# Four tiles turned by plain transposes, their token sums taken by VectorE: a modulated, quantised FFN on one core

## The chip, the cores and the metric

One Trainium2 chip, one core. The metric is the device time of one execution in microseconds (us). The engines are TensorE (PE; PEld is its weight load), VectorE (DVE), ScalarE (ACT), GpSimd (POOL) and SyncE (SP, which here only issues DMAs).

## What is computed

x has 16 samples ("tiles" below) of 128 tokens by 256 features; cond has 16 rows of 128. With W3, b3, W2, b2 and the FFN weights w1 (1024x256) and w2 (256x1024):

```
q_emb = relu(cond @ W3 + b3)                              # one row of 256 for each sample
xx    = (n * x + sum of x over the n = 128 tokens) * q_emb
y     = relu(xx @ W2 + b2)
h     = gelu(quant8(y) @ ternary(w1).T)                   # bitlinear
out   = x + quant8(h) @ ternary(w2).T
```

quant8 scales each token's row by 127 over its largest absolute value and rounds; ternary scales a whole weight by the mean of its absolute values, rounds and clips to -1..1. Note the n * x + sum term: it is a product over tokens with a matrix that has n + 1 on its diagonal and 1 elsewhere.

## The kernel before, in words

Tiles go in pairs p (U = 2, tiles 2p and 2p + 1, called u = 0, 1). The order of each engine's work is written out by hand as a list of calls at the end of that engine's block (SyncE from L195, GpSimd L281, ScalarE L393, VectorE L558, TensorE L755). An engine takes its list strictly in order and waits on counting semaphores, so an instruction that waits holds up all that stand behind it.

One pair runs like this. TensorE's turn_x(p, u) (L644 to 653) multiplies x with the matrix `mix` in float32, for each of two 128x128 blocks; this turns the block (features on partitions) and does n * x + sum at once. ScalarE's scaled_x (L318 to 327) evicts the two blocks from PSUM with the factor q. TensorE's y_product (L655 to 664) multiplies with W2 in float32. VectorE's y_largest (L477 to 488) adds the bias row, which stands on all partitions as `cb2`, takes the row maximum and writes y; y_scale takes a reciprocal. GpSimd's y_integers (L246 to 259) makes the integers in three instructions, SyncE's turn_y transposes them by DMA. Then per tile t: h_product (L680 to 697, after the pair's turn_y and after gelu(t - 2)), gelu on ScalarE (L334), g_largest and g_scale on VectorE, g_integers on GpSimd, turn_g by DMA (the last four tiles by TensorE), o_product on TensorE (L710) and output on VectorE (L527), and a store.

Beside this the two weights are made ternary. For weight n, ScalarE and VectorE each sum the absolute values of one half (w_abs, L329 and L494), TensorE's w_total(n) adds over partitions (L670), VectorE's w_scale(n) makes the mean and its inverse (L499), GpSimd rounds two halves (w_rounded, L261), VectorE clips them (w_clipped, L509), SyncE transposes them by DMA (turn_w1, turn_w2). h_product(0) waits for both halves of w1 and for the mean of both weights (L683 to 686).

The bias row b2 reaches all partitions by a TensorE product of a column of ones with the row (spread_cb2, L666) into PSUM and a copy by VectorE (cb2_kept, L473). TensorE's list begins with warm-up products, turn_cond, turn_x(0, 0), q_product, spread_cb2, turn_x(0, 1), turn_x(1, *), then y_product(0, *), which waits for the load of W2 (cond_W2; ScalarE's queue, L315).

Of the kernel before, what the change touches and what calls it, by code (L numbers as in the profile page):

```python
# [5 lines left out]
def adaln_bit_ffn_kernel(  # L6
# [12 lines left out]
    fp32 = mybir.dt.float32  # L19
# [3 lines left out]
    ALU = mybir.AluOpType  # L23
# [17 lines left out]
    U = 2  # L41
# [4 lines left out]
    LAST = (B - 1) % G_SLOTS  # L46
    WARM_UP = 7
# [4 lines left out]
    with ctx:  # L52
        def sb(name, shape, dt):
            return ctx.enter_context(nc.sbuf_tensor(name, shape, dt))

        def sem(name):
            return ctx.enter_context(nc.semaphore(name))
# [23 lines left out]
        q = sb("q", [P, B, C], fp32)  # L81
        w_rows = sb("w_rows", [P, 2, 2], fp32)
# [33 lines left out]
        cb2_ps = banks[:, 2, 0:D]  # L116
# [11 lines left out]
        def o_ps(t):  # L128
# [9 lines left out]
        condT_ps_ok, condT_ok, q_ps_ok, q_ok, cb2_ps_ok, cb2_ok = (  # L138
            sem(n) for n in ("condT_ps_ok", "condT_ok", "q_ps_ok", "q_ok", "cb2_ps_ok", "cb2_ok"))
# [3 lines left out]
        xT_ps_ok, xxT_ok = sem("xT_ps_ok"), sem("xxT_ok")  # L143
        y_ps_ok, y_ok = sem("y_ps_ok"), sem("y_ok")
# [24 lines left out]
        def _(sp):  # L169
# [36 lines left out]
            turn_y(0)  # L206
            turn_w1(0)
            turn_w1(1)
            turn_y(1)
            turn_y(2)  # L210
            turn_w2(0)
            turn_w2(1)
            turn_y(3)
            turn_y(4)
            turn_g(0)
# [3 lines left out]
            turn_y(5)  # L219
            turn_g(4)  # L220
            turn_g(5)
            turn_y(6)
            turn_g(6)
            turn_y(7)
            turn_g(7)
# [12 lines left out]
        def _(pool):  # L238
# [5 lines left out]
                                    base=0, pattern=[[-1, P]], channel_multiplier=1).then_inc(mix_ok, 1)  # L244

# [34 lines left out]

            y_integers(0)  # L281
            w_rounded(0, 0, w1_f, w1_i)
            w_rounded(0, 1, w1_f, w1_i)
            y_integers(1)
            y_integers(2)
            w_rounded(1, 0, w2_f, w2_i)
            w_rounded(1, 1, w2_f, w2_i)
            y_integers(3)
            y_integers(4)
            g_integers(0)  # L290
# [3 lines left out]
            y_integers(5)  # L294
            g_integers(4)
            g_integers(5)
            y_integers(6)
            g_integers(6)
            y_integers(7)
            g_integers(7)  # L300
# [10 lines left out]
        def _(act):  # L311
# [6 lines left out]
            def scaled_x(p, u):  # L318
                act.wait_ge(xT_ps_ok, U * p + 1 if u == 0 and X_BANK[p][0] != X_BANK[p][1] else U * (p + 1))
                if p == 0:  # L320
                    act.wait_ge(q_ok, C)
                if p >= XT_SLOTS:
                    act.wait_ge(y_ps_ok, U * (p - XT_SLOTS) + u + 1)
                for c in range(C):
                    last = nc.scalar.activation(xxT[:, p % XT_SLOTS, u, c, :], xT_ps[p][u][:, c, :], ACT.Copy,  # L325
                                                scale=q[:, U * p + u, c:c + 1])
                last.then_inc(xxT_ok, 1)
# [70 lines left out]
            scaled_x(2, 0)  # L398
            w_abs(0, w1_f)
            scaled_x(2, 1)  # L400
            scale_of_h(0)
            scaled_x(3, 0)
            scaled_x(3, 1)
            w_abs(1, w2_f)
            scaled_x(4, 0)
            scaled_x(4, 1)
            scaled_x(5, 0)
            scaled_x(5, 1)
            scale_of_h(1)
            scale_of_h(2)  # L410
            scale_of_h(3)
            scaled_x(6, 0)
            gelu(0)
            gelu(1)
            scaled_x(6, 1)
            gelu(2)
            gelu(3)
            w2_row_sums(0)
            gelu(4)
            gelu(5)  # L420
            w2_row_sums(1)
            scale_of_o(1)
            w2_diagonal()
            gelu(6)
            gelu(7)
            scaled_x(7, 0)
            scaled_x(7, 1)
            scale_of_h(4)
            store_pair(1)
            scale_of_h(5)  # L430
            scale_of_h(6)
            gelu(8)
            scale_of_o(3)
            scale_of_o(5)
            scale_of_h(7)
            gelu(9)
            store_pair(3)
            scale_of_o(7)
            gelu(10)
            gelu(11)  # L440
            scale_of_o(9)
            gelu(12)
            gelu(13)
            scale_of_o(11)
            gelu(14)
            scale_of_o(13)
            last_gelu()
            turned_g(12)
            turned_g(13)
            turned_g(14)  # L450
            scale_of_o(14)
# [5 lines left out]
        def _(dve):  # L457
# [102 lines left out]
            cb2_kept()  # L560
            y_largest(0)
            y_scale(0)
            w_abs(0, w1_f)
            w_scale(0)
            y_largest(1)
            y_scale(1)
            w_clipped(0, 0, w1_i, w1_q)
            w_clipped(0, 1, w1_i, w1_q)
            y_largest(2)
            y_scale(2)  # L570
            w_abs(1, w2_f)
            y_largest(3)
            w_scale(1)
            y_scale(3)
            y_largest(4)
            y_scale(4)
            w_clipped(1, 0, w2_i, w2_q)
# [7 lines left out]
            y_largest(5)  # L585
            g_largest(4)
            y_scale(5)
            g_largest(5)
            y_largest(6)
            g_scale(5)  # L590
            output(0)
            g_largest(6)
            output(1)
            y_scale(6)
            g_largest(7)
            g_scale(7)
            y_largest(7)
            output(2)
            y_scale(7)
            g_largest(8)  # L600
            output(3)
            g_largest(9)
            g_scale(9)
            output(4)
            g_largest(10)
            output(5)
            g_largest(11)
# [12 lines left out]
            last_g_scale()  # L620
            last_g_integers()
            output(11)
            output(12)
            last_turned_g()
            output(13)
# [4 lines left out]
        def _(pe):  # L630
# [13 lines left out]
            def turn_x(p, u):  # L644
                for n, (a, b) in enumerate(X_LOADS):
                    if u == 0 and a == U * p:
                        pe.wait_ge(x_in[n], 16)
                if u == 0 and tiles_before(p):
                    pe.wait_ge(xxT_ok, tiles_before(p))
                for c in range(C):  # L650
                    last = nc.tensor.matmul(xT_ps[p][u][:, c, :], x_sb[:, U * p + u, c * P:(c + 1) * P],  # L651
                                            mix[:, :], start=True, stop=True)
                last.then_inc(xT_ps_ok, 1)
# [108 lines left out]
            spread_cb2()  # L762
# [10 lines left out]
            w_total(0)  # L773
            turn_x(3, 0)
            turn_x(3, 1)
            y_product(2, 1)
# [7 lines left out]
            w_total(1)  # L784
            y_product(4, 1)
            turn_x(6, 0)
            turn_x(6, 1)
            h_product(0)
            h_product(1)
            y_product(5, 0)  # L790
            h_product(2)
            h_product(3)
            y_product(5, 1)
            turn_x(7, 0)
            h_product(4)
            turn_x(7, 1)
            h_product(5)
            y_product(6, 0)
            h_product(6)
            y_product(6, 1)  # L800
            h_product(7)
            o_product(0)
            o_product(1)
            h_product(8)
            y_product(7, 0)
            y_product(7, 1)
            o_product(2)
# [4 lines left out]
            h_product(11)  # L812
            o_product(5)
            h_product(12)
            h_product(13)
            o_product(6)
            h_product(14)
            o_product(7)
# [3 lines left out]
            turn_g(12)  # L822
            turn_g(13)
            o_product(10)
            turn_g(14)
            o_product(11)
            o_product(12)
            last_turn_g(0)
            last_turn_g(1)
            o_product(13)  # L830
# [26 lines left out]
```

## Time and profile before

| | us |
|---|---|
| median of two runs | 65.23 (63.62 and 66.84) |
| the profiled execution | 63.82 |
| its span in the trace | 61.9 |
| TensorE busy | 57.9 (94%) |
| VectorE busy | 44.6 (72%) |
| ScalarE busy | 39.2 (63%) |
| GpSimd busy | 37.4 (60%) |

The span is the part of the execution that the trace covers; 1.9 us lie around it. Busy shares are averages over the whole span. The mean granted TensorE clock is 0.999 of full.

### The profile page before, as it was taken

The page shows a single profiled execution, that of the slowest core. Times are in us where ns is not written, and L with a number is a line of the kernel's source. Part 1 is how long each engine was busy: PE and PEld are TensorE (multiplying, and loading weights), DVE is VectorE, ACT ScalarE, POOL GpSimd, SP SyncE. Part 2 cuts the span into 40 slices and gives each one's busy share as a digit, 9 for nine tenths or more (in the row PEclk, how much of TensorE's full clock was granted, in tenths as well). Part 3 has the DMA queues.
Part 4 walks back from the last instruction along what each step waited for, and adds up shares of the span by engine and source line. Part 5 has one row for each costly group of instructions (what it writes and reads, how often), then busy time and mean ns, then how long its engine had stood idle before and what let it go on. Part 6 is the DMA issues. An engine that isn't in the chain of part 4 may idle for free.

```text
span 61.9 us, 1219 instructions
## 1 busy us (share of the span) xinstructions
PE 57.9 (94%) x382; PEld 43.4 (70%) x382; DVE 44.6 (72%) x112; ACT 39.2 (63%) x81; POOL 37.4 (60%) x51
## 2 busy tenths in 40 slices
PE   5999889999999999999999999999999999999920
PEld 1347679897898956586775878657756779989800
DVE  0215004917499699999999999989999998896530
ACT  0253470947819649999899949548868791993000
POOL 5100000637999899989798788987937689451000
PEclk9999999999999999999999999999999999999999
DMA  0697999999988640996598969499989999197172
GB/s 0 177 244 242 314 355 392 395 376 349 210 155 158 121 85 0 170 183 122 116 181 175 214 121 96 120 302 262 225 119 201 192 186 176 42 341 251 54 255 85
DMA packets 27356, 12.02 MB, mean 194 GB/s; under 512 B 21571, under 2 KB 27094, under 8 KB 27350
## 3 DMA queue, kind: packets, MB, share of 16 engines
q1 hardware_dynamic: 26212, 10.88, 76.9%
q10 hardware_dynamic: 1138, 1.06, 6.2%
q8 instruction: 3, 0.05, 0.4%
q14 instruction: 3, 0.02, 0.1%
HBM read 4.60 MB, written 2.10 MB: 108 GB/s over the span
## 4 chain that ended last, share of the span: by engine, by line
PE 83%; DMA 9%; ACTq 2%; DVE 1%; issue 0%
PE banks L662 23%; PE banks L721 23%; PE banks L693 22%; DMA cw<-in_L_cond_W_dram 9%; PE banks L651 9%; PE banks L734 2%; PE banks L714 2%; ACTq L314 1%; DVE x_sb L530 1%; ACTq L313 1%; PE banks L747 1%; ACTq L312 1%; PE banks L677 0%
## 5 line engine op out<-in xcount | busy, mean ns | idle before, releaser
L272 POOL TENSOR_SCALAR gq<-g,g_inv 128x1024 f16<-128x1024 f32 x15 | 16.8, 1123 | 3.8 <-DVE g_inv L525 2.9
L516 DVE TENSOR_REDUCE g_max<-g 128x1 f32<-128x1024 f32 x15 | 17.8, 1207 | 0.0
L340 ACT ACTIVATE g<-banks,h_scale 128x1024 f32<-128x1024 f32 x15 | 16.2, 1108 | 2.5 <-PE banks L693 2.5
L662 PE MATMUL banks<-cw,xxT 128*128 128x256 f32 x64 | 15.9, 384 | 0.3 <-DMA cw<-in_L_cond_W_dram 0.3
L721 PE MATMUL banks<-w2T,gqT 128*128 128x256 bf16 x128 | 16.0, 273 | 0.0
L693 PE MATMUL banks<-w1T,yqT 128*128 128x512 bf16 x64 | 15.9, 379 | 0.0
L253 POOL TENSOR_SCALAR y_i<-y,y_inv 128x256 int8<-128x256 f32 x16 | 8.8, 565 | 10.0 <-DVE y_inv L492 9.6
L325 ACT ACTIVATE xxT<-banks,q 128x128 f32<-128x128 f32 x32 | 9.4, 372 | 7.5 <-PE banks L651 5.8
L721 PEld LDWEIGHTS banks<-w2T,gqT 128*128 128x128 f16 x128 | 12.3, 98 | 2.5 <-DMA gqT<-gq 0.5
L662 PEld LDWEIGHTS banks<-cw,xxT 128*128 128x128 f32 x64 | 11.7, 190 | 2.7 <-DMA cw<-in_L_cond_W_dram 0.5
L693 PEld LDWEIGHTS banks<-w1T,yqT 128*128 128x128 bf16 x64 | 6.3, 98 | 5.1 <-issue 0.2
L530 DVE SCALAR_TENSOR_TENSOR x_sb<-banks,o_scale,x_sb 128x256 f32<-128x256 f32 x16 | 7.7, 482 | 2.4 <-PE banks L721 2.2
L486 DVE CUSTOM_DVE_ANT_0 y<-banks,cb 128x256 f32<-128x256 f32 x16 | 6.1, 420 | 4.5 <-PE banks L662 4.5
L651 PE MATMUL banks<-mix,x_sb 128*128 128x128 f32 x64 | 9.0, 281 | 0.2 <-DMA x_sb<-in_x_dram 0.2
L651 PEld LDWEIGHTS banks<-mix,x_sb 128*128 128x128 f32 x64 | 8.2, 191 | 1.1 <-DMA x_sb<-in_x_dram 0.4
L264 POOL TENSOR_SCALAR w_i<-w_f,w_inv 128x1024 int8<-128x1024 f32 x4 | 5.0, 1255 | 1.5 <-DVE w_inv L507 1.4
L259 POOL TENSOR_SCALAR yq<-y_i 128x512 bf16<-128x512 int8 x8 | 4.9, 614 | 0.7
L512 DVE TENSOR_SCALAR w_q<-w_i 128x1024 bf16<-128x1024 int8 x4 | 3.4, 880 | 1.3 <-POOL w_i L264 1.3
L753 PE MATMUL banks<-const-bfloat16-1.0 128*128 128x512 bf16 x7 | 3.1, 627 | 0.8 <-PEq L846 0.8
L385 ACT ACTIVATE gqT<-banks 128x1024 f16<-128x1024 f16 x3 | 2.9, 1022 | 1.5 <-PE banks L734 1.5
L357 ACT ACTIVATE h_scale<-y_step,w_mean 128x2 f32<-128x2 f32 x8 | 2.1, 313 | 1.9 <-DVE w_mean L504 0.9
L714 PE MATMUL banks<-w_diag,base_h 128*128 128x256 f16 x12 | 3.3, 273 | 0.0
(50 smaller groups left out, 37.3 us busy)
## 6 DMA issues: line engine op xcount, KB each, us to landing
w_f<-in_L_ffn_w_dram SPq DMA_DIRECT2D x2, 1024.0 KB, 9.0
out_dram<-x_sb SPq DMA_DIRECT2D x5, 256.0 KB, 2.5
x_sb<-in_x_dram SPq DMA_DIRECT2D x4, 256.0 KB, 5.1
x_sb<-in_x_dram SPq DMA_DIRECT2D x2, 512.0 KB, 10.8
out_dram<-x_sb ACTq DMA_DIRECT2D x2, 256.0 KB, 3.7
cw<-in_L_cond_W_dram ACTq DMA_DIRECT2D x1, 256.0 KB, 5.7
gqT<-gq SPq DMA_TRANSPOSE x12, 3.4
cw<-in_L_cond_W_dram ACTq DMA_DIRECT2D x1, 128.0 KB, 2.8
```

The costliest lines, as they stand in the source:

```text
L253: last = nc.gpsimd.tensor_scalar(y_i[:, s, u, :], y[:, p % Y_SLOTS, u, :], y_inv[:, t:t + 1], QMAX, ALU.mult, ALU.mult)
L264: nc.gpsimd.tensor_scalar(w_i[:, at], w_f[:, at], w_inv[:, n:n + 1], 1.0, ALU.mult, ALU.mult).then_inc(w_i_ok, 1)
L272: nc.gpsimd.tensor_scalar(gq[:, s, :], g[:, s, :], g_inv[:, t:t + 1], G_BASE, ALU.mult, ALU.add).then_inc(gq_ok, 1)
L325: last = nc.scalar.activation(xxT[:, p % XT_SLOTS, u, c, :], xT_ps[p][u][:, c, :], ACT.Copy, scale=q[:, U * p + u, c:c + 1])
L340: nc.scalar.activation(g[:, s, :], h_ps[t % 2].rearrange("p b n -> p (b n)"), ACT.Gelu_apprx_tanh, scale=h_scale[:, t:t + 1]).then_inc(g_o ...
L486: nc.vector.tensor_tensor_reduce(out=y[:, s, u, :], in0=y_ps[p][:, u, :], in1=cb2[:, :], scale=1.0 / QMAX, scalar=EPS / QMAX, op0=ALU.add, ...
L516: nc.vector.tensor_reduce(g_max[:, t:t + 1], g[:, t % G_SLOTS, :], AX.X, ALU.max, apply_absolute_value=True).then_inc(g_max_ok, 1)
L530: nc.vector.scalar_tensor_tensor(out=x_sb[:, t, :], in0=o_ps(t), scalar=o_scale[:, t:t + 1], in1=x_sb[:, t, :], op0=ALU.mult, op1=ALU.add) ...
L651: last = nc.tensor.matmul(xT_ps[p][u][:, c, :], x_sb[:, U * p + u, c * P:(c + 1) * P], mix[:, :], start=True, stop=True)
L662: last = nc.tensor.matmul(y_ps[p][:, u, :], xxT[:, p % XT_SLOTS, u, c, :], cw2[:, c, :], start=c == 0, stop=c == C - 1)
L693: last = nc.tensor.matmul(h_ps[t % 2][:, n, :], yqT[:, p, (t % U) * C + c, :], w1T[:, n * KH:(n + 1) * KH, c, :], start=c == 0, stop=c == ...
L721: last = nc.tensor.matmul(o_ps(t), gqT[:, s, k, :], w2T[:, :, k, :], start=t >= TURNED_BY_PE and k == 0, stop=k == K - 1)
```

## The change

For the pairs in SUMMED = 1, 2 (tiles 2 to 5) turn_x becomes a plain float32 transpose with the identity as the moving operand. VectorE's x_summed reduces the turned blocks over tokens, out of PSUM (one reduction of 128x512 for a pair), and multiplies the four sums with q; ScalarE's eviction of these pairs is Identity with scale n * q (q_n, made once by VectorE) and the product as its bias, and waits for both. The bias row is spread by GpSimd's partition_broadcast, the first call of its list, straight into `cb2`; the TensorE product and VectorE's copy are gone. All five lists are re-ordered.

```
+    SUMMED = range(1, 3)
...
 turn_x:
+                    if p in SUMMED:
+                        last = nc.tensor.transpose(xT_ps[p][u][:, c, :], x_sb[:, U * p + u, c * P:(c + 1) * P], ident[:, :])
+                    else:
+                        last = nc.tensor.matmul(xT_ps[p][u][:, c, :], x_sb[:, U * p + u, c * P:(c + 1) * P],
+                                                mix[:, :], start=True, stop=True)
 scaled_x:
+                t = U * p + u
+                if p in SUMMED:
+                    act.wait_ge(q_n_ok, 1)
+                    act.wait_ge(x_bias_ok, p - SUMMED.start + 1)
                 for c in range(C):
+                    if p in SUMMED:
+                        last = nc.scalar.activation(xxT[:, p % XT_SLOTS, u, c, :], xT_ps[p][u][:, c, :], ACT.Identity,
+                                                    scale=q_n[:, t, c:c + 1], bias=x_bias[:, t, c:c + 1])
...
 GpSimd:
+            def cb2_spread():
+                pool.wait_ge(cb2_in, 16)
+                nc.gpsimd.partition_broadcast(cb2[:, :], cb2_row[:, :]).then_inc(cb2_ok, 1)
 VectorE:
-            def cb2_kept():
-                dve.wait_ge(cb2_ps_ok, 1)
-                nc.vector.tensor_copy(cb2[:, :], cb2_ps).then_inc(cb2_ok, 1)
+            def q_times_n():
+                dve.wait_ge(q_ok, C)
+                nc.vector.tensor_scalar(q_n[:, :, :], q[:, :, :], float(N), None, ALU.mult).then_inc(q_n_ok, 1)
+
+            def x_summed(p):
+                dve.wait_ge(xT_ps_ok, U * (p + 1))
+                nc.vector.tensor_reduce(x_sum[:, U * p:U * (p + 1), :].rearrange("p u c -> p (u c)"),
+                                        banks[:, X_BANK[p][0], :].rearrange("p (k n) -> p k n", n=N), AX.X,
+                                        ALU.add).then_inc(x_sum_ok, 1)
+                dve.wait_ge(q_ok, C)
+                dve.wait_ge(x_sum_ok, p - SUMMED.start + 1)
+                nc.vector.tensor_tensor(out=x_bias[:, U * p:U * (p + 1), :], in0=x_sum[:, U * p:U * (p + 1), :],
+                                        in1=q[:, U * p:U * (p + 1), :], op=ALU.mult).then_inc(x_bias_ok, 1)
 TensorE:
-            def spread_cb2():
-                pe.wait_ge(cb2_in, 16)
-                nc.tensor.matmul(cb2_ps, ones[0:1, :], cb2_row[:, :], start=True, stop=True).then_inc(cb2_ps_ok, 1)
 h_product(0):
-                    pe.wait_ge(cb2_ok, 1)
```

The new lists, as far as the first tiles go and where they differ (the later parts keep the pattern):

```
TensorE   turn_cond, turn_x(0,0), q_product, turn_x(0,1), turn_x(1,0), turn_x(1,1), y(0,0), y(0,1),
          turn_x(2,0), turn_x(2,1), y(1,0), y(1,1), y(2,0), turn_x(3,0), turn_x(3,1), w_total(0), y(2,1),
          y(3,0), y(3,1), turn_x(4,*), turn_x(5,*), y(4,0), w_total(1), turn_x(6,0), y(4,1), turn_x(6,1),
          y(5,0), y(5,1), h(0), h(1), turn_x(7,0), h(2), h(3), turn_x(7,1), h(4), y(6,0), y(6,1), h(5), h(6),
          y(7,0), y(7,1), o(0), h(7), h(8), o(1), o(2), h(9), ... turn_g(14), o(11), o(12), o(13), last_turn_g, o(14), o(15)
VectorE   turned_cond, q_kept, q_times_n, x_summed(1), y_largest(0), x_summed(2), y_scale(0), y_largest(1),
          y_scale(1), w_abs(0), w_scale(0), y_largest(2), w_clipped(0,0), w_clipped(0,1), y_scale(2), w_abs(1),
          w_scale(1), y_largest(3), y_scale(3), y_largest(4), w_clipped(1,0), y_largest(5), y_scale(4),
          y_scale(5), w_clipped(1,1), g_largest(0), ...
ScalarE   scaled_x(0,*), scaled_x(1,*), scaled_x(2,0), scaled_x(2,1), w_abs(0), scaled_x(3,*), scale_of_h(0),
          w_abs(1), scaled_x(4,*), scale_of_h(1), scaled_x(5,0), scale_of_h(2), scaled_x(5,1), scaled_x(6,*),
          scale_of_h(3), w2_row_sums(0), gelu(0), gelu(1), gelu(2), gelu(3), scaled_x(7,0), gelu(4), ...
GpSimd    cb2_spread, y_integers(0), y_integers(1), w_rounded(0,0), w_rounded(0,1), y_integers(2),
          w_rounded(1,0), y_integers(3), w_rounded(1,1), y_integers(4), y_integers(5), g_integers(0), ...
SyncE     ..., turn_y(0), turn_y(1), turn_w1(0), turn_w1(1), turn_y(2), turn_y(3), turn_w2(0), turn_w2(1),
          turn_y(4), turn_y(5), turn_g(0), ...
```

## Rows read from the trace of the kernel before

**Rows 1.** The page's part 1: busy us (share of the span) and instructions.

```profile
PE 57.9 (94%) x382; PEld 43.4 (70%) x382; DVE 44.6 (72%) x112; ACT 39.2 (63%) x81; POOL 37.4 (60%) x51
```

**Rows 2.** The chain that ended last: start us, us, what, instructions.

```profile
2.29 5.71 DMA cw<-in_L_cond_W_dram
8.04 1.99 PE banks L662 x8
10.04 0.89 PE banks L651 x8
10.93 2.59 PE banks L662 x12
...
24.78 1.73 PE banks L693 x8
...
51.98 0.89 PE banks L734 x16
...
59.26 0.48 DVE x_sb L530
```

**Rows 3.** Stretches: busy us (instructions) of each engine, granted clock, DMA share, GB/s.

```profile
12.00:16.00 4.00, 4.00 (x25) 3.40 (x24) 2.13 (x10) 2.77 (x10) 2.50 (x4) 1.00 1.07 360
...
52.00:56.00 4.00, 4.00 (x51) 3.69 (x49) 3.48 (x9) 3.27 (x5) 2.19 (x3) 1.00 0.64 196
```

**Rows 4.** Timeline, 0 to 16 us: start us, us, engine, what [idle before].

```profile
9.87 1.05 PE L651 MATMUL banks<-mix,x_sb 128*128 128x128 f32 x8
10.19 0.42 DVE L486 CUSTOM_DVE_ANT_0 y<-banks,cb 128x256 f32<-128x256 f32 x1 [4.03 <-PE banks L662]
...
10.77 2.76 PE L662 MATMUL banks<-cw,xxT 128*128 128x256 f32 x12
...
11.09 1.20 DVE L496 TENSOR_REDUCE w_rows<-w_f 128x1 f32<-128x1024 f32 x1
11.27 0.94 POOL L253 TENSOR_SCALAR y_i<-y,y_inv 128x256 int8<-128x256 f32 x2 [9.55 <-DVE y_inv L492]
...
12.29 0.61 POOL L259 TENSOR_SCALAR yq<-y_i 128x512 bf16<-128x512 int8 x1
...
12.52 0.62 ACT L325 ACTIVATE xxT<-banks,q 128x128 f32<-128x128 f32 x2
...
13.36 0.28 PE L677 MATMUL banks<-w_rows,const-float32-1.0 128*128 128x2 f32 x2
...
14.06 0.16 DVE L507 RECIPROCAL w_inv<-w_mean 128x1 f32<-128x1 f32 x1
...
14.32 2.75 POOL L264 TENSOR_SCALAR w_i<-w_f,w_inv 128x1024 int8<-128x1024 f32 x2 [1.41 <-DVE w_inv L507]
...
14.47 1.86 PE L662 MATMUL banks<-cw,xxT 128*128 128x256 f32 x7
```

**Rows 5.** Timeline, 16 to 36 us, same columns.

```profile
17.10 0.69 DVE L512 TENSOR_SCALAR w_q<-w_i 128x1024 bf16<-128x1024 int8 x1 [0.94 <-POOL w_i L264]
...
20.05 0.28 PE L677 MATMUL banks<-w_rows,const-float32-1.0 128*128 128x2 f32 x2
...
23.09 2.12 ACT L340 ACTIVATE g<-banks,h_scale 128x1024 f32<-128x1024 f32 x2 [0.24 <-PE banks L693]
...
27.20 0.61 PE L651 MATMUL banks<-mix,x_sb 128*128 128x128 f32 x4
```

**Rows 6.** Groups by line and form: busy us, mean ns of one, idle before.

```profile
L316 ACT ACT_TABLE_LOAD x1 | 1.3, 1283 | 2.7 <-issue 2.7
...
L535 DVE TENSOR_REDUCE half_max<-g 128x1 f32<-128x512 f32 x1 | 0.7, 675 | 0.0
...
L633 PE MATMUL banks<-ident,cond_sb 18*128 18x18 f32 x1 | 0.2, 232 | 0.0
```

**Rows 7.** DMA issues: us from issue to landing last.

```profile
w1T<-w_q SPq DMA_TRANSPOSE x2, 3.1
```

**Rows 8.** Instructions that read the bias row: ns min/median/max, first and last start.

```profile
L668 PE MATMUL banks<-cb_row,const-float32-1.0 x2: 374/426/478, 5.0 to 5.3; 1*128 1x256 f32 x2
```

More of the change, by code:

```diff
@@ L81, in adaln_bit_ffn_kernel @@
         q = sb("q", [P, B, C], fp32)
+        q_n = sb("q_n", [P, B, C], fp32)
+        x_sum = sb("x_sum", [P, B, C], fp32)
+        x_bias = sb("x_bias", [P, B, C], fp32)
         w_rows = sb("w_rows", [P, 2, 2], fp32)
@@ L206, in _ @@
             turn_y(0)
+            turn_y(1)
             turn_w1(0)
             turn_w1(1)
-            turn_y(1)
             turn_y(2)
+            turn_y(3)
             turn_w2(0)
             turn_w2(1)
-            turn_y(3)
             turn_y(4)
+            turn_y(5)
             turn_g(0)
@@ L218, in _ @@
             turn_g(3)
-            turn_y(5)
+            turn_y(6)
             turn_g(4)
             turn_g(5)
-            turn_y(6)
             turn_g(6)
+            turn_g(7)
             turn_y(7)
-            turn_g(7)
             turn_g(8)
@@ L293, in _ @@
             g_integers(3)
[L294 removed]
+            y_integers(6)
             g_integers(4)
             g_integers(5)
[L297 removed]
             g_integers(6)
+            g_integers(7)
             y_integers(7)
[L300 removed]
             g_integers(8)
@@ L398, in _ @@
             scaled_x(2, 0)
+            scaled_x(2, 1)
             w_abs(0, w1_f)
-            scaled_x(2, 1)
-            scale_of_h(0)
             scaled_x(3, 0)
             scaled_x(3, 1)
+            scale_of_h(0)
             w_abs(1, w2_f)
@@ L406, in _ @@
             scaled_x(4, 1)
+            scale_of_h(1)
             scaled_x(5, 0)
+            scale_of_h(2)
             scaled_x(5, 1)
-            scale_of_h(1)
-            scale_of_h(2)
+            scaled_x(6, 0)
+            scaled_x(6, 1)
             scale_of_h(3)
-            scaled_x(6, 0)
+            w2_row_sums(0)
             gelu(0)
             gelu(1)
-            scaled_x(6, 1)
             gelu(2)
             gelu(3)
-            w2_row_sums(0)
+            scaled_x(7, 0)
             gelu(4)
+            scale_of_h(4)
+            w2_row_sums(1)
+            scaled_x(7, 1)
             gelu(5)
-            w2_row_sums(1)
+            w2_diagonal()
             scale_of_o(1)
-            w2_diagonal()
+            scale_of_h(5)
             gelu(6)
             gelu(7)
[L426 to L431, printed above, removed]
             gelu(8)
             scale_of_o(3)
+            store_pair(1)
             scale_of_o(5)
-            scale_of_h(7)
             gelu(9)
             store_pair(3)
+            gelu(10)
+            scale_of_h(6)
+            scale_of_h(7)
+            gelu(11)
+            gelu(12)
             scale_of_o(7)
-            gelu(10)
-            gelu(11)
             scale_of_o(9)
-            gelu(12)
             gelu(13)
+            gelu(14)
+            last_gelu()
             scale_of_o(11)
-            gelu(14)
+            turned_g(12)
             scale_of_o(13)
-            last_gelu()
-            turned_g(12)
+            scale_of_o(14)
             turned_g(13)
             turned_g(14)
-            scale_of_o(14)
             scale_of_o(15)
@@ L559, in _ @@
             q_kept()
-            cb2_kept()
+            q_times_n()
+            x_summed(1)
             y_largest(0)
+            x_summed(2)
             y_scale(0)
+            y_largest(1)
+            y_scale(1)
             w_abs(0, w1_f)
             w_scale(0)
-            y_largest(1)
-            y_scale(1)
+            y_largest(2)
             w_clipped(0, 0, w1_i, w1_q)
             w_clipped(0, 1, w1_i, w1_q)
-            y_largest(2)
             y_scale(2)
             w_abs(1, w2_f)
+            w_scale(1)
             y_largest(3)
-            w_scale(1)
             y_scale(3)
             y_largest(4)
+            w_clipped(1, 0, w2_i, w2_q)
+            y_largest(5)
             y_scale(4)
-            w_clipped(1, 0, w2_i, w2_q)
+            y_scale(5)
             w_clipped(1, 1, w2_i, w2_q)
@@ L584, in _ @@
             g_scale(3)
-            y_largest(5)
+            y_largest(6)
             g_largest(4)
-            y_scale(5)
+            y_scale(6)
             g_largest(5)
-            y_largest(6)
+            y_largest(7)
+            output(0)
             g_scale(5)
-            output(0)
             g_largest(6)
+            g_largest(7)
             output(1)
-            y_scale(6)
-            g_largest(7)
             g_scale(7)
-            y_largest(7)
             output(2)
-            y_scale(7)
             g_largest(8)
             output(3)
+            y_scale(7)
             g_largest(9)
+            output(4)
             g_scale(9)
-            output(4)
             g_largest(10)
+            g_largest(11)
             output(5)
-            g_largest(11)
             g_scale(11)
@@ L620, in _ @@
             last_g_scale()
+            output(11)
             last_g_integers()
-            output(11)
             output(12)
+            output(13)
             last_turned_g()
-            output(13)
             output(14)
@@ L772, in _ @@
             y_product(2, 0)
-            w_total(0)
             turn_x(3, 0)
             turn_x(3, 1)
+            w_total(0)
             y_product(2, 1)
@@ L784, in _ @@
             w_total(1)
+            turn_x(6, 0)
             y_product(4, 1)
-            turn_x(6, 0)
             turn_x(6, 1)
+            y_product(5, 0)
+            y_product(5, 1)
             h_product(0)
             h_product(1)
-            y_product(5, 0)
+            turn_x(7, 0)
             h_product(2)
             h_product(3)
-            y_product(5, 1)
-            turn_x(7, 0)
+            turn_x(7, 1)
             h_product(4)
-            turn_x(7, 1)
+            y_product(6, 0)
+            y_product(6, 1)
             h_product(5)
-            y_product(6, 0)
             h_product(6)
[L800 to L804, printed above, removed]
             y_product(7, 0)
             y_product(7, 1)
+            o_product(0)
+            h_product(7)
+            h_product(8)
+            o_product(1)
             o_product(2)
@@ L812, in _ @@
             h_product(11)
+            h_product(12)
             o_product(5)
-            h_product(12)
             h_product(13)
             o_product(6)
+            o_product(7)
             h_product(14)
-            o_product(7)
             h_product(15)
@@ L822, in _ @@
             turn_g(12)
+            o_product(10)
             turn_g(13)
-            o_product(10)
             turn_g(14)
@@ L827, in _ @@
             o_product(12)
+            o_product(13)
             last_turn_g(0)
             last_turn_g(1)
-            o_product(13)
             o_product(14)
```

20 lines of the change are left out of this document (10 added, 10 removed).

## The prediction

> **What bounds the kernel now.** I read four views, in this order. The page's summary first: TensorE is busy 57.9 of 61.9 us, VectorE 44.6 [rows 1]. A share alone proves little, so next the chain that ended last, in order of time. It has one wait at its head, 5.71 us for the load of cond_W2; from 8.04 us it is TensorE's own work, piece after piece, until VectorE's last output at 59.26 [rows 2]. The reader is to see that nothing but TensorE stands in it for 51 us. The stretch view agrees: from 12 to 16 us TensorE is busy 4.00 of 4.00 at the full granted clock, from 52 to 56 too, while VectorE moves from 2.13 to 3.48 [rows 3]. Then I laid the timeline of the first 24 us beside the written orders, since what is changed lies there [rows 4, 5]. So a gain can only be TensorE work that leaves the chain behind 8.04, or one of TensorE's few small waits there; a loss is any new wait of TensorE.
>
> Times below are starts in the timeline. Three steps of y_product hold TensorE 2.59 us and two of h_product 1.73, so one of either 0.865; turn_x takes 0.89 for a pair, 8 instructions of 0.111 [rows 2].
>
> **The transposes.** In pairs 1 and 2 a float32 product of two instructions for each 128x128 block becomes one transpose. Pair 1 is turned before 8.04, where TensorE waits for the weights anyway: worth nothing. Pair 2 starts at 9.87 and lies on the chain [rows 4]. No float32 128x128 transpose is in the trace; the small one of cond is a single instruction [rows 6], where a product has two. The nearest rows in size: float16 transposes at 0.056 each (16 in 0.89 us), the float32 products at 0.111 an instruction, 0.222 a block [rows 2]. I take 0.11 a block, as one instruction is left of two: 4 blocks in 0.45, a cut of 0.45 us; the ends are 0.22 in all (cut 0.67) and 0.89 (cut 0).
>
> The float16 transposes of the tail ran in a stretch at granted clock 1.00, the 2.4 GHz level, right behind matmuls [rows 2, 3]. The Trainium skill ("TensorE: Matmul & The Clock Gate", Part 4) reports some 275 ns for a transpose inside a kernel, and that the clock gate does not count transposes as work. By that page pair 2 would take 1.1 us and the sum below would be some 0.15 us higher; the trace has a fifth of it, so the trace decides.
>
> **What the cut meets.** y_product(2, 0) now needs a longer path. VectorE starts y_largest(0) at 10.19, when y_product(0, 1) is out, and is free for an operation that does not hang on it 0.70 later, at 10.89 [rows 4]; x_summed(2) stands behind it in the new order, though its transposes are out by about 10.5. Its reduction of 128x512 out of PSUM is not in the trace; the nearest row is 0.675 for 128x512 out of SBUF, the bounds are 0.42 (y_largest's pass over 256 columns of PSUM) and 1.20 (a reduction of twice as much) [rows 4, 6]. I take 0.675, the same size. With the small product (0.16, as VectorE's other small operations [rows 4]) and two hand-overs of 0.04, x_bias is there at 11.80. ScalarE's two evictions take 0.62 [rows 4]; Identity with a bias has no row, and I take it like the Copy (a table load at 1.28 [rows 6] would be the upper end, nothing the lower). So y_product(2, 0) starts at about 12.55. Before, two steps behind 10.77 brought it to 12.50 [rows 4]. TensorE reaches it at 9.87 + 0.45 + 1.73 = 12.05 and stands 0.5 us: the whole cut is given back, at any speed of the transposes from 0 to 0.67. A reduction at its bounds would move the start to 12.30 or 13.05.
>
> **w_total(0).** It needs both halves of the weight's absolute sum. VectorE: y_product(1, 1) is out at 12.2, y_largest(1) and y_scale(1) take 12.25 to 13.15 (0.90 from 10.19 to 11.09 before), w_abs(0) 1.20 more, to 14.35 [rows 4]. ScalarE's half, behind scaled_x(2, 1), is through near 13.9. TensorE has done y_product(2, 0) and turn_x(3) by 12.55 + 0.87 + 0.89 = 14.31, and takes w_total(0) at 14.45 where before it stood at 13.36 [rows 4]. y_product(2, 1) follows at 14.58, 0.11 later than before (14.47 in the timeline). The weight's scale, though, is now 1.1 us later, and what hangs on it is next.
>
> **w_total(1).** w_inv(0) was there at 14.22, 0.86 behind w_total(0) [rows 4]; now at 15.31. GpSimd has finished y_integers(0) and (1), which stand ahead of the rounding now, at about 15.2 (from 12.0, 1.6 us each as 0.94 and 0.61 [rows 4]), so that move costs nothing by 0.1. w_rounded(0) takes 2.75 for both halves [rows 4], to 18.16; the last w_clipped 0.69 [rows 5], to 18.9; y_scale(2) and w_abs(1) of 1.20 stand behind it on VectorE, until 20.1. TensorE does y_product(2, 1), (3, 0), (3, 1), turn_x(4), turn_x(5) and y_product(4, 0) from 14.58 in 5.25 us, to about 19.85, and would wait for w_total(1) until 20.25. Before it stood at 20.05 [rows 5]. New lag: 0.2.
>
> **From there to the end.** turn_x(6), y_product(4, 1), (5, 0), (5, 1), h_product(0) and (1) end at 25.6; before, the same work in its other order was done by 27.20 with h_product(2) and (3) besides [rows 5], so at 25.47 without them. SyncE's queue: turn_y(1) passes the two w1 transposes, but its input is ready at 15.2 and theirs at 17.3 and 18.9, so they wait for VectorE; w1T lands 3.1 later [rows 7], at 22.0, and h_product(0) is only due at 23.9. turn_y(3) passes turn_w2, which o_product(0) needs at 34: nothing. Next to be late is ScalarE: h_product(2) and (3) need the two gelus, 2.12 for both [rows 5], that begin at 24.95, since y_product(5) was moved ahead of them: 0.1 more. Pursued by the same durations the later orders keep their feeds (the last turn_g stands one step further back, 0.88 us of room), and the lag of 0.25 reaches the end. Moves with one answer, at nothing: scale_of_h, row sums, stores, outputs; TensorE's backlog of eight o_products behind h_product(15) covers them, and an output later by more than one o_product would show.
>
> **The bias row.** Removed: two TensorE instructions (0.43 each, at 5.0) [rows 8] and VectorE's copy behind them, both before 8.04: worth nothing. Added: a GpSimd broadcast to 128x256, not in the trace; the nearest rows are 0.47 for 128x256 (two in 0.94) and, as upper end, 1.38 for 128x1024 (two in 2.75) [rows 4]. I take the first, as the size is the same. The row had landed by 5.0 [rows 8], GpSimd sits idle for 9.55 us up to 11.27 [rows 4], and y_largest(0) wants it at 10.19: hidden. Were that cover gone, y_largest(0), x_summed(2) and TensorE behind them would move one for one, and y_integers too.
>
> **Sum.** Cut -0.45, wait at y_product(2, 0) +0.50, weight totals +0.15 (0.06 up to 14.58, the rest at w_total(1)), gelu +0.1, together +0.30; less 0.05 for small waits of before that are not repeated: +0.25. The profiled execution took 63.82 (span 61.9 and 1.9 around it), so 64.1 us. The two runs shown are 63.62 and 66.84, median 65.23; the sum goes by the profiled one, which agrees with the faster. Own range of this case 63.5 to 64.7.
>
> **Rivals.** (1) The cut comes through: if the sums come half a microsecond sooner, TensorE keeps 0.45, and of its present small waits (from 14.47 to 20.05, 5.58 us for the steps that make 5.25 [rows 4, 5]) 0.3 go: 63.1. For it: those waits are there; against: y_largest(0) stands ahead of the sum in VectorE's order. (2) The other side: GpSimd is not back in time. The decisive point is y_integers(0) at 12.0, with 0.2 of room. If this first broadcast must fetch code, and GpSimd fetch its former code again for the arithmetic, each fetch goes through DMA queues that moved 256 KB in 5.71 us in that stretch [rows 2]: 1.72 (where its idle time begins) + 5.71 + 0.47 + 5.71 = 13.6, 1.6 late. The rounding, w_clipped, w_abs(1) and w_total(1) follow, and TensorE waits 1.4 longer at that one place: 65.5. If a fetch costs as little as ScalarE's table load, 1.28 [rows 6], both fit and the rival is nothing. For it: nothing in this trace uses such an operation, so nothing shows that its code lies ready; against: 9.55 us of idle time to hide it.
>
> The Trainium skill ("GPSIMD Engine Reference", 2.1 Instruction dispatch) puts the first call of a freshly loaded GpSimd kernel at about 6 us. By that, an estimate from the page, two would end at 14.2 and the time would be 66.1; no row here shows one.
>
> (3) The reduction costs 1.20: y_product(2, 0) at 13.05 and w_total(0) behind it, 64.6. That the transposes are no quicker than the products, so that the change does not do what it says, would leave 64.1, since y_product(2, 0) waits for the sum anyway.
>
> **Chances.** Forecast 0.44, (1) 0.14, (2) 0.36, (3) 0.06. About 2% (1.28 us) is what a measurement of this kernel can tell from no change: below 62.54 or above 65.10. Faster takes 0.06, the lower part of (1); slower 0.33 of (2), 0.02 of the forecast's spread and 0.01 of (3), 0.36; the rest, 0.58, is within. The range 63.0 to 66.6 leaves out the lower part of (1) and about 0.10 of (2), fetches still longer or in turn with the waits.
>
> **What would show it.** Right: TensorE idle about 0.5 us ahead of y_product(2, 0), released by ScalarE, and ScalarE by x_bias; w_total(0) near 14.4 and w_total(1) near 20.2; the broadcast over before 10 us; h_product(0) near 23.9. Wrong: y_integers(0) much later than 12.0 (rival 2), no wait at y_product(2, 0) (rival 1), a reduction near 1.2 (rival 3), an added table load, or a wait in the part behind 26 us, which I worked out with least care.

## The result, and the profile after

The changed kernel takes 74.45 us (median of 11 runs, 73.99 to 75.77), the kernel before 65.21 (10 runs, 63.08 to 66.95). The ratio is 1.1695, 95% interval 1.1619 to 1.1771: slower by 17%. The profiled execution took 75.1 us. Executions of one kernel differ by some per cent, and the ratios compare only those within 1.5% of each kernel's fastest; in the traces of only_sums, sum_first, broadcast_unused and spread_by_pe_again the first y_products take about twice their time (3.62 to 3.78 us for 8 instructions in place of 1.99), so only the durations named are read from these. The page of the changed kernel, busy time, the clock line of its 40 slices and the chain by engine:

```profile
span 73.2 us, 1213 instructions
...
PE 59.9 (82%) x372; PEld 44.5 (61%) x372; DVE 45.4 (62%) x116; ACT 39.5 (54%) x81; POOL 36.9 (50%) x52
...
PEclk9999999999999555556999999999999999999999
...
PE 69%; issue 19%; DMA 3%; DVE 3%; ACTq 1%; POOL 1%; ACT 1%; DVEq 0%
```

Against [rows 1] TensorE has gained 2 us of busy time, though its list became shorter, and its share fell from 94% to 82%. The chain, which was TensorE from end to end [rows 2], now holds 19% of "issue": time in which an engine waited for nothing that the profile shows. The timeline of GpSimd says where (last, what ended its idle time):

```profile
1.68 0.29 POOL L247 TENSOR_SCALAR_AFFINE_SELECT mix<-const-float32-1.0 128x128 f32<-128x128 f32 x1
11.28 0.55 POOL L252 PARTITION_BROADCAST cb<-cb_row  x1 [9.30 <-issue]
19.83 0.94 POOL L261 TENSOR_SCALAR y_i<-y,y_inv 128x256 int8<-128x256 f32 x2 [8.00 <-issue]
```

Before, GpSimd's 9.55 us of idle time ended with VectorE's y_inv [rows 4]. Now 9.30 us end with nothing named, the broadcast takes 0.55, and 8.00 us more go by before y_integers(0), whose input VectorE had ready at 13.6. The instructions by line show what the sequencer put there, a configuration of GpSimd ahead of the broadcast and another ahead of the first arithmetic:

```profile
L252 POOLq MODIFY_POOL_CONFIG  x2: 13/13/13, 1.9 to 2.0; - x2
...
L261 POOLq MODIFY_POOL_CONFIG  x2: 129/129/129, 11.8 to 11.8; - x2
```

What passes in the two idle stretches is not recorded; "change of code" is the name for them below. A configuration alone does not make one: two stand ahead of the first affine select of the kernel before as well, at 1.1, and GpSimd waits 0.2 us there. The bias row itself lands at 3.84 us, as the chain shows, so of the 9.30 us up to 1.86 may be a wait for the row, and 7.44 are not:

```profile
1.67 2.17 DMA cb_row<-in_L_cond_b_dram
3.84 7.44 issue
```

The chain in order of time (start us, us, what) and stretches of 2 us show what TensorE had of it. In the stretches the third column from the right is the granted clock:

```profile
21.17 1.02 PE banks L695 x4
22.19 5.64 issue
27.83 0.56 PE banks L706 x2
28.39 1.06 PE banks L684 x4
29.45 1.71 PE banks L695 x4
...
34.98 1.73 PE banks L721 x8
```

```profile
22.00:24.00 2.00, 0.19 (x1) 0.00 (x0) 0.00 (x0) 0.86 (x4) 1.82 (x3) 1.00 0.29 66
24.00:26.00 2.00, 0.00 (x0) 0.00 (x0) 1.66 (x2) 0.00 (x0) 1.40 (x2) 0.54 0.29 66
...
28.00:30.00 2.00, 2.00 (x8) 1.91 (x9) 1.38 (x8) 0.00 (x0) 1.28 (x2) 0.50 1.66 170
...
36.00:38.00 2.00, 2.00 (x12) 1.02 (x9) 1.67 (x3) 2.00 (x2) 1.84 (x3) 1.00 0.05 10
```

TensorE comes to w_total(1) at 22.2 and waits 5.64 us. The way back: w_total(1) needs VectorE's w_abs(1), which stands behind w_clipped(0), which waits for GpSimd's rounding, which stands behind y_integers(0) and (1). While TensorE stood idle its clock fell to 0.50, the 1.2 GHz level; the stretches show it there until 34 us, though TensorE was busy again from 27.8, and back at 1.00 from 36. A y_product step took 1.71 in place of 0.865 [rows 2], and h_product(0) began at 34.8.

The parts that the forecast priced are in the changed kernel's timeline as well:

```profile
10.31 0.60 PE L682 MATMUL banks<-ident,x_sb 128*128 128x128 f32 x4
...
10.74 1.89 PE L695 MATMUL banks<-cw,xxT 128*128 128x256 f32 x8
...
11.86 0.43 DVE L514 CUSTOM_DVE_ANT_0 y<-banks,cb 128x256 f32<-128x256 f32 x1 [3.61 <-POOL cb L252]
...
12.56 0.69 DVE L497 TENSOR_REDUCE x_sum<-banks 128x4 f32<-128x512 f32 x1
...
13.63 1.50 ACT L339 ACTIVATE xxT<-banks,x_bias,q_n 128x128 f32<-128x128 f32 x4 [3.75 <-DVE x_bias L502]
...
14.58 1.10 PE L695 MATMUL banks<-cw,xxT 128*128 128x256 f32 x4 [1.94 <-ACT xxT L339]
```

Four transposes hold TensorE from 10.31 to 10.74, 0.108 each where a block took 0.222 [rows 2]. This is the spacing of their starts; the records overlap, and one is 273 ns long (min/median/max):

```profile
L682 PE MATMUL banks<-ident,x_sb x8: 272/273/329, 6.6 to 10.6; 128*128 128x128 f32 x8
```

The sum takes 0.69. The cut is there, and y_product(2, 0) gives it back: it waits 1.94 for ScalarE, ScalarE for the sum's product, and the sum stands behind y_largest(0), which here waits 3.61 for the late bias row.

### The profile page after: what moved, and what is told of

It reads as the page before. It is cut to its first block, busy times and chain, and to the rows that moved or that the text cites. A ratio compares the mean times of both kernels' runs of the same rounds, so it can differ in the third digit from the quotient of the medians.

```text
span 73.2 us, 1213 instructions
## 1 busy us (share of the span) xinstructions
PE 59.9 (82%) x372; PEld 44.5 (61%) x372; DVE 45.4 (62%) x116; ACT 39.5 (54%) x81; POOL 36.9 (50%) x52
## 2 busy tenths in 40 slices
DMA packets 27356, 12.02 MB, mean 164 GB/s; under 512 B 21571, under 2 KB 27094, under 8 KB 27350
## 4 chain that ended last, share of the span: by engine, by line
PE 69%; issue 19%; DMA 3%; DVE 3%; ACTq 1%; POOL 1%; ACT 1%; DVEq 0%
PE banks L721 19%; PE banks L749 19%; PE banks L695 18%; PE banks L684 7%; DMA cb_row<-in_L_cond_b_dram 3%; PE banks L762 2%; PE banks L742 2%; DVE y L514 1%; PE banks L706 1%; DVE x_sum L497 1%; POOL cb L252 1%; ACT xxT L339 1%; DVE x_sb L558 1%; PE banks L775 1%; ACTq L322 1%
## 5 line engine op out<-in xcount | busy, mean ns | idle before, releaser
L695 PE MATMUL banks<-cw,xxT 128*128 128x256 f32 x64 | 17.8, 424 | 3.2 <-ACT xxT L339 1.9
L695 PEld LDWEIGHTS banks<-cw,xxT 128*128 128x128 f32 x64 | 13.1, 215 | 5.9 <-DVE y_step L514 2.3
L261 POOL TENSOR_SCALAR y_i<-y,y_inv 128x256 int8<-128x256 f32 x16 | 8.0, 510 | 12.0 <-issue 8.0
L342 ACT ACTIVATE xxT<-banks,q 128x128 f32<-128x128 f32 x24 | 7.1, 374 | 12.6 <-PE banks L684 12.6
L684 PE MATMUL banks<-mix,x_sb 128*128 128x128 f32 x48 | 7.9, 306 | 0.0
L684 PEld LDWEIGHTS banks<-mix,x_sb 128*128 128x128 f32 x48 | 7.3, 215 | 0.6
L339 ACT ACTIVATE xxT<-banks,x_bias,q_n 128x128 f32<-128x128 f32 x8 | 3.0, 456 | 5.4 <-DVE x_bias L502 5.4
L706 PE MATMUL banks<-w_rows,const-float32-1.0 128*128 128x2 f32 x4 | 0.8, 279 | 5.6 <-issue 5.6
L252 POOL PARTITION_BROADCAST cb<-cb_row x1 | 0.6, 553 | 9.3 <-issue 9.3
L706 PEld LDWEIGHTS banks<-w_rows,const-float32-1.0 128*128 128x128 f32 x4 | 0.8, 251 | 6.0 <-issue 6.0
```

The source lines that it names most:

```text
L261: last = nc.gpsimd.tensor_scalar(y_i[:, s, u, :], y[:, p % Y_SLOTS, u, :], y_inv[:, t:t + 1], QMAX, ALU.mult, ALU.mult)
L695: last = nc.tensor.matmul(y_ps[p][:, u, :], xxT[:, p % XT_SLOTS, u, c, :], cw2[:, c, :], start=c == 0, stop=c == C - 1)
```

## The experiments

Theory L: the whole loss beyond the forecast is GpSimd's two changes of code. Rival S: the sums, Identity evictions and new orders cost by themselves. The first four kernels undo or do one part each.

**spread_by_pe.**

```
-            cb2_spread()                  (GpSimd)
+            spread_cb2()                  (TensorE, behind q_product, as before)
+            cb2_kept()                    (VectorE, behind q_times_n)
```

> The changed kernel with one thing undone: the bias row is spread by TensorE and copied by VectorE as before; sums, transposes and all new orders stay. Theory L (the loss is GpSimd's two code changes around the broadcast, 9.3 and 8.0 us of idle time): GpSimd starts y_integers(0) near 12.0, w_total(1) stands near 20.2, no clock below 1.0, and the time is 64.1 (63.3 to 65.0), the forecast. Rival S (the sums and the orders cost by themselves): TensorE still waits several us, 68 or more.

Measured 65.44 us, ratio to before 1.0244 (1.0077 to 1.0411). Its timeline:

```profile
12.16 0.93 POOL L259 TENSOR_SCALAR y_i<-y,y_inv 128x256 int8<-128x256 f32 x2 [10.45 <-DVE y_inv L521]
```

```profile
13.05 1.10 PE L697 MATMUL banks<-cw,xxT 128*128 128x256 f32 x4 [0.70 <-ACT xxT L336]
...
14.88 0.28 PE L712 MATMUL banks<-w_rows,const-float32-1.0 128*128 128x2 f32 x2
...
20.60 0.35 PE L712 MATMUL banks<-w_rows,const-float32-1.0 128*128 128x2 f32 x2
...
24.38 1.89 PE L728 MATMUL banks<-w1T,yqT 128*128 128x512 bf16 x8
...
43.17 1.05 PE L756 MATMUL banks<-w2T,gqT 128*128 128x256 bf16 x8 [0.27 <-DMA gqT<-gq]
```

y_integers(0) at 12.16, w_total(1) at 20.60, clock 1.0: with GpSimd's broadcast gone, 9 us of the loss are gone. Theory L holds for these. But 65.4 lies above the expected 65.0, and the ratio's interval above 1: the rest of the change is not quite free.

**only_broadcast.** The kernel before, with the change's cb2_spread in place of TensorE's product and VectorE's copy.

> The kernel before with one thing of the change: the bias row is spread by GpSimd; no sums, old orders. Theory L: both idle stretches of GpSimd come back (9 and 8 us), y_integers(0) starts near 19.8 in place of 11.3, the rounding of w1 and all behind it are 7 to 8 us late, time 71 to 75. Rival S: at most 1 us slower, 64 to 65.

Measured 72.62 us, ratio 1.1395 (1.1278 to 1.1511). GpSimd's timeline has both idle stretches again:

```profile
10.22 0.55 POOL L247 PARTITION_BROADCAST cb<-cb_row  x1 [8.25 <-issue]
18.93 0.93 POOL L256 TENSOR_SCALAR y_i<-y,y_inv 128x256 int8<-128x256 f32 x2 [8.16 <-issue]
```

This one edit alone makes most of the loss, in the old orders too.

**only_orders.** spread_by_pe with `SUMMED = range(0)` and without q_times_n and x_summed.

> The changed kernel without sums and plain transposes (all pairs through the matrix as before) and with the bias row spread by TensorE: the new orders alone. Forecast's walk: y_product(2, 0) at 12.5, w_total(0) near 14.4, w_total(1) near 20.2, so 64.0 (63.3 to 65.0). Rival S: the new orders hold a wait that the walk missed, 66 or more.

Measured 65.76 us, ratio 1.032 (1.0123 to 1.0517): slower than expected. Its chain has a wait of 0.48 us ahead of w_total(0), and small ones behind it. So the new orders alone cost 1 to 5% by the interval (the two traced spans, 63.4 and 61.9, differ by 1.5 us), which the forecast put at nearly nothing; and against spread_by_pe (1.0244) the sums and transposes neither add nor save anything that can be told.

**only_sums.** The kernel before with the plain transposes, sums and Identity evictions of tiles 2 to 5, old orders.

> The kernel before with the sums, transposes and Identity evictions of tiles 2 to 5, old orders (x_summed(1) and (2) where the change has them), bias row spread by TensorE. Forecast's walk: pair 2 is turned in 0.45 in place of 0.89 us, but y_product(2, 0) waits for the sum until 12.55, so the cut is given back: 63.8 to 64.3. If the cut comes through: 63.2 to 63.5. Rival S: 66 or more.

Inconclusive: 65.70 to 67.37 us in four runs, too far apart for a ratio. Even the lowest lies above the expected 64.3, but what the sums cost in the old orders is not settled.

**kept_busy.** The changed kernel; is the low clock a cost of its own?

```
             y_product(4, 0)
+            keep_busy(26)      # 26 x matmul(banks[:, 2, :], warm_rows, warm_columns)
             w_total(1)
```

> The changed kernel with 26 idle products (bf16, 512 columns, into a bank that nothing reads then) ahead of w_total(1), where TensorE stood idle for 5.6 us. They compute nothing of the output. Theory L says w_total(1) comes no sooner, near 27.8, since GpSimd sets it; what is won is the clock, which fell to 0.50 from 24 to 35 us. If the low clock costs by itself: granted clock 1.00 throughout, h_product(0) near 31.5 in place of 34.8, time 71.0 to 72.0. If the late inputs set the time anyway and the clock is only a sign: 74 or more.

Measured 73.36 us, between the two expectations. TensorE in its timeline, then the chain:

```profile
27.73 0.35 PE L706 MATMUL banks<-w_rows,const-float32-1.0 128*128 128x2 f32 x2 [0.46 <-issue]
...
31.51 1.89 PE L721 MATMUL banks<-w1T,yqT 128*128 128x512 bf16 x8
...
51.39 1.05 PE L749 MATMUL banks<-w2T,gqT 128*128 128x256 bf16 x8 [1.36 <-DMA gqT<-gq]
```

```profile
45.63 0.76 POOL gq L280
46.39 4.95 DMA gqT<-gq
51.35 0.05 issue
51.39 1.05 PE banks L749 x8
```

GpSimd's two stretches are there again:

```profile
10.68 0.55 POOL L252 PARTITION_BROADCAST cb<-cb_row  x1 [8.71 <-issue]
19.75 0.93 POOL L261 TENSOR_SCALAR y_i<-y,y_inv 128x256 int8<-128x256 f32 x2 [8.52 <-issue]
```

w_total(1) is as late as before the edit, so GpSimd sets it; the clock is 1.00 and h_product(0) comes at 31.51, 3.3 us sooner, both as expected. The end does not follow: the chain now runs through GpSimd's list from its late start on, and o_product(4) waits 1.36 us for its turn_g. GpSimd has that tile's integers ready at 45.54, SyncE issues the transpose at 46.39, behind a turn_y, and it lands 4.95 us later, where the median turn_g takes 3.4; so SyncE's queue has a share in this wait. The low clock cost 3.3 us at its place and about 1 us at the end (73.36 and 74.45, medians from different rounds, without a ratio), as GpSimd's late list stands close behind it.

**sum_first.** spread_by_pe with x_summed(2) ahead of y_largest(0).

> The changed kernel with the bias row by TensorE (as in the run spread_by_pe) and x_summed(2) ahead of y_largest(0) in VectorE's list. Forecast's account of the transposes: y_product(2, 0) waited only because the sum stood behind y_largest(0), so it starts near 12.4 in place of 13.05; but w_abs(0) stays where it was, near 14.4, and w_total(0) near 14.7 in place of 14.88. So 0.1 to 0.5 us faster than spread_by_pe: 65.0 to 65.4. If the order is not what holds the cut back, y_product(2, 0) stays at 13.0.

Inconclusive: 65.57 to 68.28 us in four runs, no ratio. The wait at y_product(2, 0) is 0.33 us in its profiled execution and 0.70 in spread_by_pe's, but the y_products ahead of it took 3.78 us there for 2.01, so the two waits can't be set side by side. That the place in VectorE's list makes the wait remains argued from the first trace.

**one_change_late.** The kernel before, at the end of GpSimd's list:

```
             last_g_integers()
+            pool.wait_ge(cb2_in, 16)
+            nc.gpsimd.partition_broadcast(cb2_late[:, :], cb2_row[:, :])
```

> The kernel before with one broadcast of the bias row to a tile that nothing reads, as the last operation of GpSimd's list (near 56 us), when only transposes and stores move. It prices one change of GpSimd's code by itself. If the price is GpSimd's own and does not depend on the load traffic: again 8 to 9.5 us of idle time ahead of the broadcast. If the full DMA queues of the first 16 us made it: 6 or less. The kernel's end moves out to about 66 to 68 in the first case, 63 to 65 in the second.

```profile
62.91 0.99 POOL L280 TENSOR_SCALAR gq<-g,g_inv 128x512 f16<-128x512 f32 x1 [1.63 <-DVE g_inv L530]
70.14 0.55 POOL L312 PARTITION_BROADCAST cb_late<-cb_row  x1 [6.24 <-issue]
```

6.24 us, between the two expectations, nearer the second: most of the price is the change's own. The 8.25 to 9.30 us in the first 16 us are 2 to 3 us more, but there the row lands only at 3.84 to 4.11 us, and counted from its landing the broadcast starts 6.14 (only_broadcast) to 7.44 us later (the changed kernel). How much of the rest is the full DMA queues and how much the wait for the row is not shown.

The end, 73.06, is above both expectations, since the whole kernel runs late from its start on, by 8 us at the last g_integers (62.91 here, 54.92 before):

```profile
8.97 0.28 POOL L243 TENSOR_SCALAR_AFFINE_SELECT ident<-ident 128x128 f32<-128x128 f32 x1 [8.04 <-issue]
```

In the kernel before, this operation starts at 1.2; here GpSimd idles 8.04 us ahead of it, and nothing named ends the wait. The list of this kernel ends on the broadcast. two_changes_late (below) has one arithmetic operation behind the broadcast, and it starts on time. The likely account is that an earlier execution had left GpSimd with the broadcast's code, so that the change back was paid at the next start: a change at the end of the list is then not free either. This rests on one execution of each of the two kernels.

**broadcast_unused.** spread_by_pe, with the change's broadcast kept in its place, into a tile that nothing reads.

> The changed kernel with the bias row by TensorE, but with GpSimd's broadcast kept in its place, into a tile that nothing reads. It parts the two changes of code: the bias row is early, y_integers(0) as late as in the changed kernel (near 19.8). If the second change (back to the arithmetic) sets the time, y_product(2, 0) comes back to 13.0, w_total(1) stays near 27.8 and the time stays at 73.5 to 74.5. If the late bias row had a large share: 72 or less.

Measured 73.80 us (the changed kernel 74.45), w_total(1) at 27.17:

```profile
10.99 0.55 POOL L289 PARTITION_BROADCAST cb_unused<-cb_row  x1 [9.02 <-issue]
19.18 0.93 POOL L260 TENSOR_SCALAR y_i<-y,y_inv 128x256 int8<-128x256 f32 x2 [7.65 <-issue]
```

As theory L says: with the bias row early the time hardly moves. What sets it is that GpSimd is not back at its arithmetic. (y_product(2, 0) came at 15.38 and can't be compared, as the first y_products took 3.62 us here for 1.99.)

**row_by_dma and before_row_by_dma.** The bias row without GpSimd, TensorE or VectorE, in the changed kernel and in the one before:

```
-            act.dma_start(cb2_row[:, :], cond_b2.rearrange("(o e) -> o e", o=1)).then_inc(cb2_in, 16)
             act.dma_start(cw2[:, :, :], cond_w2.rearrange("(c p) e -> p c e", p=P)).then_inc(cw2_in, 16)
+            act.dma_start(cb2[:, :], cond_b2.partition_broadcast(P)).then_inc(cb2_in, 16)
```

> The changed kernel with the bias row brought to all partitions by one DMA that reads the row 128 times, issued behind cond_W2 on ScalarE's queue: no GpSimd broadcast, no TensorE product, no copy. Theory L: GpSimd is free at 12, no clock below 1.0, the time is that of spread_by_pe within 0.5 us, 64.9 to 65.7. If something else in the change needs TensorE or VectorE to do the row, or the row's load is late (past 10.3), y_largest(0) starts later and the time is 66 or more.

> The kernel before with the same DMA for the bias row and nothing else. The TensorE product and the copy lie ahead of 8 us, where TensorE waits for cond_W2 anyway; so no change that can be measured, ratio 0.99 to 1.01. If those two did lie on the path: 0.4 to 0.9 us faster. If the row's 128 KB delay cond_W2 or x: slower by up to 0.5 us.

Measured 65.84 us, ratio 1.0324 (1.0225 to 1.0423), and 64.79, ratio 1.0157 (1.0065 to 1.025). The first confirms theory L once more, though it lies just above the expected 64.9 to 65.7; the second is slower than it should be. Its chain starts with another load than cond_W2's [rows 2]:

```profile
2.59 10.34 DMA w_f<-in_L_ffn_w_dram
12.98 0.93 issue
```

cond_W2 lands sooner (y_product(0, 0) at 7.17 in place of 8.04), but w1 lands at 12.93, and w_total(0) waits for its sum. The row's 128 reads and the other order of ScalarE's queue came together here, so which of them does it is open. No version tried beats the kernel before.

**spread_by_pe_again.**

> The run spread_by_pe again, with more rounds, to tell whether sums and new orders are neutral or cost by themselves. Forecast: ratio to before 1.004 (64.1 on 63.8). By the first trace (y_product(2, 0) 0.55 us later than before, the lag growing to 1.5 us at the end): ratio 1.015 to 1.03.

Measured ratio 1.0208 (1.0081 to 1.0336): sums and new orders together cost 1 to 3%, as the trace said, and not 0.4%.

**two_changes_late.** one_change_late and one arithmetic operation of y_integers' form behind the broadcast.

> The kernel before with the unread broadcast at the end of GpSimd's list and behind it one arithmetic operation of y_integers' form, also unread. It prices both changes of GpSimd's code where the loads of x and the weights are long over; the first took 6.24 us so in the run one_change_late. If the traffic of the first 16 us stretched both: about 6.2 again, and 5.5 to 6.5 for the second, against 9.3 and 8.0 in the changed kernel. If the change back has a price of its own whatever the traffic: 7.5 to 8.5 for the second.

```profile
1.41 0.29 POOL L244 TENSOR_SCALAR_AFFINE_SELECT ident<-ident 128x128 f32<-128x128 f32 x1 [0.49 <-POOL ident L242]
...
63.41 0.55 POOL L313 PARTITION_BROADCAST cb_late<-cb_row  x1 [6.37 <-issue]
71.13 0.47 POOL L315 TENSOR_SCALAR late_i<-cb_late,y_inv 128x256 int8<-128x256 f32 x1 [7.16 <-issue]
```

6.37, as before, and 7.16, outside both ranges for the second. The change back has the larger price of its own, and the first 20 us add less to it (7.65 to 8.52 there).

## Why the prediction was wrong, point by point

- **The step that failed is the bias row's cover**, "hidden" in 9.55 us of idle time. The likeliest case took the broadcast for 0.47 us; it takes 0.55, but two changes of GpSimd's code stand around it, 9.30 and 8.00 us in the changed kernel, which this step put at nothing. The 9.55 us were hardly enough for the first, and nothing was left to cover the second: y_integers(0) came 7.7 us late, and without the broadcast 9 us of the time were gone (spread_by_pe). The mechanism was written down as rival (2), with a chance of 0.36, and its place and its way were right: y_integers(0), rounding, w_clipped, w_abs(1), w_total(1), TensorE.
- **The rival's size was wrong.** It took 5.71 us for a change, from a DMA's landing; the runs show 8.25 to 9.30 for the first and 7.65 to 8.52 for the second in that stretch. So y_integers(0) came at 19.8, not 13.6. Its step from 1.6 late to a wait 1.4 longer holds about as well at this size: against spread_by_pe y_integers(0) is 7.7 later and w_total(1) 7.2. The premise that each fetch goes through the recorded DMA queues finds no support: the page of the profile counts 27356 packets and 12.02 MB in both kernels.
- **Two consequences were missing.** The rival priced one wait of TensorE; the low clock behind it added 3.2 us at that place (from w_total(1) to h_product(0) 6.98 us against 3.78 in spread_by_pe), but by kept_busy only about 1 us of that reaches the end, as GpSimd's late list sets it there.
- **The Trainium skill** ("GPSIMD Engine Reference", 2.1 Instruction dispatch) gives about 6 us for the first call of a freshly loaded kernel. The late broadcasts agree, 6.24 and 6.37; among the loads of the first 16 us it was up to 9.30, or 7.44 counted from the row's landing, so there the measurement goes beyond it. The rival's 5.71 from the nearest row is almost the same figure, by luck, as it is a load of 256 KB; by either source the time was 65.5 or 66.1, against 74.45 measured.
- **The transposes**: right, 0.43 for 0.45. The 275 ns of the Trainium skill ("TensorE: Matmul & The Clock Gate", Part 4) agree with the length of one record here, 273. But records overlap, and four in a row start 108 ns apart, which is what each costs TensorE. The prediction set the page's length against a spacing (0.056; the records of those float16 transposes are 219 ns long), so its "a fifth" and its 1.1 us for pair 2 compare unlike things. **The sum**: right, 0.69 for 0.675. **Identity with a bias**: 0.456 an eviction where Copy takes 0.374 here; taken as equal. Both evictions of y_product(2, 0) are in its path.
- **The walk of the rest**, by spread_by_pe: y_product(2, 0) 13.05 for 12.55 (0.15 of it cond_W2's later landing, the rest evictions and hand-overs; the terms that the prediction names add up to 12.42, and 0.13 of hand-overs stand in it unnamed), w_total(0) 14.88 for 14.45, w_total(1) 20.60 for 20.25, h_product(0) 24.38 for 23.9. Its order is right and its lag 0.35 to 0.5 too small, and in the part behind 26 us it grows to 1.5: small waits of 0.07 to 0.15 at h_products and y_products, and 0.43 at o_product(4), start to start, for its turn_g. There the chain that ended last comes through GpSimd's list, from y_integers(0) at 12.16 on: in the new orders GpSimd is about as tight as TensorE, which the prediction did not see. "The later orders keep their feeds" was wrong by about 1 us. That the cut is given back is borne out by that trace.

## What to carry to other kernels

An operation that an engine has not used so far can cost more by what must be made ready than by itself, and again when the engine returns to its old work: count both ways, and look in the trace for idle time that nothing ends, with a configuration instruction at its head. Where no row shows such a price, do not put it at nothing because there is idle time to hide it: work out what follows if that cover is too short. Then ask who stands behind that engine, not only who waits for the result: here the late row hardly mattered, the late return did. And a wait on the busiest engine can cost twice, once for itself and once for the clock behind it, though here little of the second reached the end.

## What the runs showed of the hardware

- GpSimd's change of code: 6.24 and 6.37 us to the broadcast's, 7.16 back, when little else moved; 8.25 to 9.30 (6.14 to 7.44 counted from the landing of the row) and 7.65 to 8.52 in the first 20 us, with the DMA engines full until about 16 us. Why it is longer there is not shown beyond that.
- In one_change_late, whose list ends on the broadcast, GpSimd idled 8.04 us ahead of its first affine select; in two_changes_late, with one arithmetic operation behind the broadcast, 0.49. That the code of one execution stays for the next is the likely reason, not a tested one.
- Four float32 128x128 transposes in a row hold TensorE 0.108 us each, though the record of one is 0.273 long; the float32 product that one replaces holds it 0.222.
- After TensorE had stood idle from 22.2, its granted clock was 0.54 in the stretch from 24 to 26 us and 0.50 until 34; 26 idle products in that gap kept it at 1.00.
